# Peer-expert block behind cross-attention on 8 cores: one load for keys and context, a later load of the spread matrix, new orders

**Profiler page.** The page is one execution under the profiler, slowest core; times in us unless marked ns, Lnnn a source line. Parts: engine busy times, 40 slices in busy tenths (PEclk is TensorE's granted clock), DMA queues, the critical chain, the costliest instruction groups (busy, mean ns, idle before and its releaser), DMA issues.

```text
span 104.1 us, 1889 instructions; the slowest of 8 cores (102.4 to 104.4 us)
## 1 busy us (share of the span) xinstructions
PE 92.3 (89%) x562; PEld 61.8 (59%) x569; DVE 79.8 (77%) x299; ACT 67.2 (64%) x95; POOL 41.8 (40%) x101
## 2 busy tenths in 40 slices
PE   5904998999999999789987798899999999999991
PEld 2204656878776957555553356436853875838990
DVE  1321399895498999399899999999999749599951
ACT  3300324235676736999999999798979979794300
POOL 4261301304059699497998999000710080000000
PEclk9999999999999976999999999999999999999999
DMA  1999880000000000000000000000000000000000
GB/s 46 175 268 319 274 338 17 0 6 0 0 0 3 6 3 0 3 0 0 3 0 6 0 0 0 0 0 0 0 25 0 9 5 20 0 0 0 0 24 27
DMA packets 2425, 4.11 MB, mean 39 GB/s; under 512 B 240, under 2 KB 1776, under 8 KB 2288
## 3 DMA queue, kind: packets, MB, share of 16 engines
q1 hardware_dynamic: 1984, 3.15, 9.9%
q0 software_dynamic: 144, 0.52, 1.8%
q10 hardware_dynamic: 288, 0.33, 1.3%
HBM read 3.74 MB, written 0.26 MB: 38 GB/s over the span
## 4 chain that ended last, share of the span: by engine, by line
PE 52%; DVE 11%; POOL 10%; ACT 9%; DMA 7%; issue 7%; SPq 1%; DVEq 0%; POOLq 0%
PE psum L428 9%; PE psum L438 9%; DMA ctxT<-in_ctxT 7%; PE psum L457 7%; ACT below L592 5%; PE psum L447 4%; PE psum L418 4%; PE psum L373 3%; DVE sorted L786 3%; PE psum L359 3%; POOL sims_hl L657 2%; POOL probsT L695 2%; PE psum L349 2%; POOL cands L681 2%; DVE peak L759 2%
## 5 line engine op out<-in xcount | busy, mean ns | idle before, releaser
L592 ACT ACTIVATE below<-psum,best 128x1024 bf16<-128x1024 f32 x32 | 34.3, 1123 | 2.8 <-PE psum L428 2.5
L825 DVE SCALAR_TENSOR_TENSOR probsT<-psum,probsT 128x1024 f32<-128x1024 f32 x24 | 28.7, 1219 | 2.4 <-PE psum L438 1.2
L428 PE MATMUL psum<-spread,simsT 128*128 128x512 f32 x64 | 24.2, 476 | 0.8 <-DVE probsT L825 0.5
L438 PE MATMUL psum<-below,below_ident 128*128 128x512 bf16 x58 | 17.8, 383 | 1.5 <-ACT below L592 0.7
L695 POOL TENSOR_TENSOR probsT<-probsT,scores 128x1024 f32<-128x1024 f32 x4 | 9.5, 2371 | 16.4 <-ACT probsT L599 8.5
L428 PEld LDWEIGHTS psum<-spread,simsT 128*128 128x128 f32 x64 | 11.2, 193 | 7.7 <-DVE probsT L825 2.9
L642 POOL TENSOR_SCALAR var_eps<-mean_var 128x1 f32<-128x1 f32 x8 | 1.5, 191 | 21.7 <-DVE mean_var L717 21.6
L438 PEld LDWEIGHTS psum<-below,below_ident 128*128 128x128 bf16 x64 | 4.5, 98 | 8.5 <-ACT below L592 6.2
L284 PE MATMUL psum<-zeros 128*128 128x512 bf16 x25 | 8.8, 423 | 0.3
L418 PEld LDWEIGHTS psum<-xnT,downT 128*128 128x128 f32 x64 | 7.9, 197 | 1.2 <-DVE probsT L825 0.4
L418 PE MATMUL psum<-xnT,downT 128*128 128x128 f32 x64 | 8.2, 282 | 0.0
(11 more groups left out here) (83 smaller groups left out, 160.6 us busy)
## 6 DMA issues: line engine op xcount, KB each, us to landing
wqT<-in_wqT SPq DMA_DIRECT2D x1, 1024.0 KB, 10.8
spread<-in_spread POOLq DMA_DIRECT2D x1, 512.0 KB, 7.7
downT<-in_downT SPq DMA_DIRECT2D x1, 512.0 KB, 11.5
up<-in_up SPq DMA_DIRECT2D x1, 512.0 KB, 11.9
x_in<-in_x SPq DMA_DIRECT2D x2, 128.0 KB, 5.2
keysT<-in_keysT SPq DMA_DIRECT2D x1, 256.0 KB, 7.9
out<-y_out SPq DMA_DIRECT2D x4, 64.0 KB, 1.5
for_out<-in_for_out ACTq DMA_DIRECT2D x1, 192.0 KB, 5.8
```

Source lines behind the costliest of these rows:

```text
L428: mm = pe.matmul(ps[:, s * BANK:(s + 1) * BANK], simsT[:, t, h, :], spread[:, s * BANK:(s + 1) * BANK], start=True, stop=False, skip_group ...
L438: mm = pe.matmul(bank(b + s), below_ident[:], below[:, b // 2, s * BANK:(s + 1) * BANK], start=False, stop=True, skip_group_check=True)
L592: nc.scalar.activation(below[:, p.bank // 2, :], p.ps[:], ACT.Relu, scale=-1.0, bias=best[:, t, h, TOP - 1:TOP]).then_inc(below_ready[p.ba ...
L825: ins = nc.vector.scalar_tensor_tensor(kept(t), p.ps[:], 0.0, kept(t), ALU.max, ALU.add)
```

**Old kernel.**

| | before |
|---|---|
| time, median of 3 runs | 107.31 us (106.77 to 107.62) |
| profiled execution, its own time | 106.36 us |
| span of its slowest core, as the page has it | 104.1 us (cores 102.4 to 104.4) |
| TensorE matmul busy | 92.3 us (89%) |
| VectorE busy | 79.8 us (77%) |
| ScalarE busy | 67.2 us (64%) |
| GpSimd busy | 41.8 us (40%) |
| bytes moved by the DMA engines | 4.11 MB |

**Reference program.**

```python
# x (16, 256, 128), ctx (16, 64, 128), float32; 16 attention heads of 8
y = layernorm(x)
Q, K, V = y @ W_Q.T + b_Q, ctx @ W_K.T + b_K, ctx @ W_V.T + b_V
x = x + softmax(Q @ K.T / sqrt(8)) @ V @ W_O.T + b_O          # per head
# product-key experts: 8 heads, 2 sides of 32 keys, 1024 experts, 16 kept
z = layernorm(x)
z = z * rsqrt(mean(z * z) + 1e-5) * norm_w
sim = einsum('bthpd,hkpd->pbthk', (z @ wq).reshape(B, T, 8, 2, 128), keys)
s1, i1 = top_k(sim[0], 16); s2, i2 = top_k(sim[1], 16)
score, pick = top_k(s1[..., :, None] + s2[..., None, :], 16)  # over the 256 sums
idx = take(i1 * 32 + i2, pick)
out = x + sum_k gelu(z . expert_down[idx]) * relu(score) * expert_up[idx]
```

**Change tried.** The turned context of each core's two batches (64 columns each, no longer doubled to 128) is appended to the columns of for_kv, and the separate load of ctxT goes. The value projection, which had the doubled context as its weights, is now two matmuls into the two halves of the partitions. for_out is issued by SyncE behind x and ahead of the keys, no longer by ScalarE. GpSimd issues the load of spread at a later place in its order, after a wait for keysT and wqT. x and out are read and written with token 2p+t on partition p, in place of token 128t+p. There is one more warm-up, the counts in `KEEP_WARM` are others (33 in all in place of 26), and all bank places, the orders of all engines, and which heads ScalarE keeps are new.

```diff
@@ -43,11 +43,11 @@
 CANDS = 2 * NK + sum(ni * nj for _, ni, _, nj in RECTS)
 
 
-ACT_HEADS = ((1, 4), (1, 4), (1, 4), (1, 4))
+ACT_HEADS = ((1, 5), (1, 5), (1, 5), (1, 5))
 
 DVE_HEADS = tuple(tuple(h for h in range(RH) if h not in a) for a in ACT_HEADS)
 
-DVE_LAST = (3, 7, 3, 7)
+DVE_LAST = (4, 6, 2, 3)
 
 OUT_ORDER = (0, 1, 2, 3)
 
...
@@ -57,7 +57,8 @@
 COL_BK = COL_WV + D
 COL_HEAD_MASK = COL_BK + 1
 COL_PAIR_MASK = COL_HEAD_MASK + GROUP
-FOR_KV = COL_PAIR_MASK + 2
+COL_CTX = COL_PAIR_MASK + 2
+FOR_KV = COL_CTX + BATCHES * CTX
 COL_EYE = 0
 COL_WQ = COL_EYE + P
 COL_BQ = COL_WQ + D
...
@@ -68,12 +69,13 @@
 COL_BO = COL_BV + D
 FOR_OUT = COL_BO + D
 
-WARM_UPS = 7
+WARM_UPS = 8
 
 KEEP_WARM = {
-    ('kv', 0): 2, ('norm', 2): 1, ('norm', 3): 1, ('pairs', 0, 0): 3, ('pairs', 0, 3): 2, ('pairs', 0, 7): 1,
-    ('pairs', 1, 1): 3, ('pairs', 1, 6): 1, ('pairs', 3, 5): 2, ('proj', 2): 1, ('q', 0): 1, ('scores', 0, 0): 1,
-    ('scores', 1, 0): 2, ('sims', 3): 1, ('simsT', 1, 1): 3, ('y', 2): 1,
+    ('folded',): 1, ('hidden', 0): 1, ('kv', 1): 3, ('norm', 3): 2, ('pairs', 0, 0): 4, ('pairs', 0, 1): 1,
+    ('pairs', 0, 4): 1, ('pairs', 0, 5): 2, ('pairs', 1, 0): 1, ('pairs', 1, 1): 2, ('pairs', 1, 5): 1,
+    ('pairs', 1, 6): 1, ('pairs', 1, 7): 2, ('pairs', 2, 1): 1, ('pairs', 3, 1): 2, ('proj', 3): 1, ('q', 1): 1,
+    ('sims', 1): 1, ('simsT', 1, 1): 3, ('simsT', 2, 1): 1, ('y', 2): 1,
 }
 
 SLOTS = BANKS // 2
...
@@ -81,45 +83,45 @@
 
 PLACES = {}
 PLACES.update({("kv", *at): b for at, b in {
-    (0,): 0, (1,): 2}.items()})
-PLACES["folded",] = 4
-PLACES["sim_w",] = 0
+    (0,): 2, (1,): 0}.items()})
+PLACES["folded",] = 5
...
-def xattn_peer_kernel(nc, x, for_kv_in, ctxT_in, for_q_in, for_out_in, wqT_in, keysT_in, downT_in, up_in, spread_in, out):
+def xattn_peer_kernel(nc, x, for_kv_in, for_q_in, for_out_in, wqT_in, keysT_in, downT_in, up_in, spread_in, out):
...
         pair_mask = for_kv[:, COL_PAIR_MASK:COL_PAIR_MASK + 2]
+        ctxT = for_kv[:, COL_CTX:COL_CTX + BATCHES * CTX].rearrange("p (b k) -> p b k", k=CTX)
         for_q = sb("for_q", [P, FOR_Q])
         ident = for_q[:, COL_EYE:COL_EYE + P]
         wqryT = for_q[:, COL_WQ:COL_WQ + D]
...
 
         x_in = sb("x_in", [P, TILES, D])
-        ctxT = sb("ctxT", [P, BATCHES, P])
...
@@ -217,17 +219,16 @@
 
         x_loaded = sems("x_loaded", BATCHES)
         for_kv_loaded = sem("for_kv_loaded")
-        ctx_loaded = sem("ctx_loaded")
         for_q_loaded = sem("for_q_loaded")
         for_out_loaded = sem("for_out_loaded")
         routing_loaded = sem("routing_loaded")
-        spread_loaded = sem("spread_loaded")
         down_loaded = sem("down_loaded")
         up_loaded = sem("up_loaded")
         out_stored = sem("out_stored")
 
         zeros_ready = sem("zeros_ready")
         idents_ready = sem("idents_ready")
+        spread_loaded = sem("spread_loaded")
         bq_ready = sem("bq_ready")
         v_ready = sem("v_ready")
 
 
-        x_v = x.rearrange("b (t p) d -> b p t d", p=P)
-        out_v = out.rearrange("b (t p) d -> (b t) p d", p=P)
+        x_v = x.rearrange("b (p t) d -> b p t d", t=BATCH_TILES)
+        out_v = out.rearrange("b (p t) d -> b t p d", t=BATCH_TILES)
 
...
@@ -322,9 +323,10 @@
             def project_kv(b):
                 ps = claim("kv", b)
                 pe.wait_ge(for_kv_loaded, 16)
-                pe.wait_ge(ctx_loaded, 16)
-                pe.matmul(ps[:, 0:CTX], wkT, ctxT[:, b, 0:CTX], start=True, stop=True)
-                give(pe.matmul(ps[:, CTX:CTX + D], ctxT[:, b, :], wvT, start=True, stop=True), "kv", b)
+                pe.matmul(ps[:, 0:CTX], wkT, ctxT[:, b, :], start=True, stop=True)
+                for half in range(2):
+                    mm = pe.matmul(ps[half * CTX:(half + 1) * CTX, CTX:CTX + D], ctxT[:, b, :], wvT, start=True, stop=True)
+                give(mm, "kv", b)
 
             def turn_y(t):
                 ps = claim("y", t)
@@ -462,26 +464,26 @@
 
             masks = [0] * SLOTS
 
-            warm_up(); project_kv(0); turn_y(1); turn_y(0); project_q(0); project_kv(1); score(0); project_q(1)
-            turn_y(2); score(1); turn_scores(0, 0); turn_scores(0, 1); project_q(2); attend(0, 0); attend(0, 1)
-            turn_scores(1, 0); score(2); fold_keys(0); turn_attn(0); turn_scores(1, 1); fold_keys(1); project_out(0)
-            attend(1, 0); fold_keys(2); fold_keys(3); turn_y(3); attend(1, 1); project_q(3); turn_norm(0)
-            turn_folded(); turn_attn(1); score(3); turn_scores(2, 1); project_out(1); turn_scores(2, 0)
-            similarities(0); attend(2, 0); turn_norm(1); attend(2, 1); similarities(1); turn_scores(3, 0)
-            turn_attn(2); turn_sims(0, 1); turn_scores(3, 1); turn_sims(0, 0); project_out(2); attend(3, 0)
-            attend(3, 1); turn_norm(2); pair(0, 4); turn_attn(3); similarities(2); pair(0, 1); hidden(0)
...
+            warm_up(); project_kv(1); turn_y(0); project_kv(0); turn_y(1); project_q(0); project_q(1); score(0)
+            turn_y(2); score(1); turn_scores(0, 0); fold_keys(0); fold_keys(1); fold_keys(2); turn_scores(0, 1)
+            attend(0, 0); project_q(2); attend(0, 1); turn_scores(1, 1); turn_scores(1, 0); turn_attn(0); score(2)
+            project_out(0); turn_y(3); attend(1, 0); fold_keys(3); project_q(3); attend(1, 1); turn_folded(); score(3)
+            turn_attn(1); turn_norm(0); turn_scores(2, 0); project_out(1); similarities(0); turn_scores(2, 1)
+            attend(2, 0); turn_scores(3, 0); attend(2, 1); turn_sims(0, 1); turn_scores(3, 1); turn_attn(2)
+            turn_norm(1); turn_sims(0, 0); project_out(2); attend(3, 0); similarities(1); attend(3, 1); pair(0, 1)
+            pair(0, 5); turn_sims(1, 1); lower(0, 1); lower(0, 5); turn_attn(3); turn_sims(1, 0); project_out(3)
...
 
         def product(engine, *name):
 
@@ -503,24 +505,23 @@
         def _(sp):
             sp.dma_start(x_in[:, 0:BATCH_TILES, :], x_v[0]).then_inc(x_loaded[0], 16)
             sp.dma_start(for_kv[:], for_kv_in).then_inc(for_kv_loaded, 16)
-            sp.dma_start(ctxT[:], ctxT_in).then_inc(ctx_loaded, 16)
             for b in range(1, BATCHES):
                 tiles = slice(b * BATCH_TILES, (b + 1) * BATCH_TILES)
                 sp.dma_start(x_in[:, tiles, :], x_v[b]).then_inc(x_loaded[b], 16)
+            sp.dma_start(for_out[:], for_out_in).then_inc(for_out_loaded, 16)
             sp.dma_start(keysT[:], keysT_in).then_inc(routing_loaded, 16)
             sp.dma_start(wqT[:], wqT_in).then_inc(routing_loaded, 16)
             sp.dma_start(downT[:], downT_in).then_inc(down_loaded, 16)
             sp.dma_start(up[:], up_in).then_inc(up_loaded, 16)
             for t in OUT_ORDER:
                 was_drained(sp, "out", t)
-                sp.dma_start(out_v[t], y_out[:, t, :]).then_inc(out_stored, 16)
+                sp.dma_start(out_v[t // BATCH_TILES, t % BATCH_TILES], y_out[:, t, :]).then_inc(out_stored, 16)
             sp.wait_ge(out_stored, 16 * TILES)
 
         @block.scalar
         def _(act):
             def load():
                 act.dma_start(for_q[:], for_q_in).then_inc(for_q_loaded, 16)
-                act.dma_start(for_out[:], for_out_in).then_inc(for_out_loaded, 16)
 
             def set_up():
                 act.wait_ge(for_q_loaded, 16)
@@ -599,20 +600,20 @@
                 nc.scalar.activation(kept_more(t, n) if n else kept(t), p.ps[:], ACT.Relu).then_inc(p.done, 1)
 
             load()
-            set_up(); copy_y(0); copy_q(0); copy_y(1); copy_q(1); copy_y(2); exps(0, 0); exps(0, 1); copy_q(2)
-            exps(1, 0); copy_attn(0); exps(1, 1); copy_y(3); copy_folded(); copy_x1(0); copy_q(3); copy_attn(1)
-            copy_sim_w(); copy_norm(0); exps(2, 1); exps(2, 0); copy_high(0); copy_sims(0); copy_norm(1); copy_high(1)
-            copy_sims(1); copy_attn(2); exps(3, 0); copy_simsT(0, 0); exps(3, 1); copy_simsT(0, 1); copy_x1(1)
-            copy_norm(2); copy_x1(2); copy_attn(3); copy_high(2); copy_sims(2); find_below(0, 1); gelu(0)
-            find_below(0, 4); copy_simsT(1, 0); keep(0, 1); keep(0, 4); copy_simsT(1, 1); copy_x1(3); copy_norm(3)
-            find_below(0, 0); find_below(0, 7); find_below(1, 1); copy_sims(3); copy_high(3); copy_simsT(2, 0)
-            copy_simsT(2, 1); keep(1, 1); find_below(1, 4); find_below(0, 2); find_below(0, 6); keep(1, 4)
...
+            copy_y(0); set_up(); copy_y(1); copy_q(0); copy_q(1); copy_y(2); exps(0, 0); exps(0, 1); copy_q(2)
+            exps(1, 1); copy_attn(0); exps(1, 0); copy_y(3); copy_folded(); copy_q(3); copy_sim_w(); copy_attn(1)
+            copy_norm(0); exps(2, 0); copy_high(0); copy_sims(0); exps(2, 1); exps(3, 0); copy_simsT(0, 1)
+            copy_attn(2); exps(3, 1); copy_x1(0); copy_norm(1); copy_simsT(0, 0); copy_high(1); copy_sims(1)
+            copy_x1(1); find_below(0, 1); find_below(0, 5); keep(0, 1); copy_attn(3); keep(0, 5); copy_simsT(1, 0)
```

(102 more changed lines are left out.)

18 lines of the change are left out of this document (3 added, 15 removed), and 6 rows, old and new, of the table PLACES.

**After the run.** Faster: a run takes 5.7% less time than it did.

| | before | after |
|---|---|---|
| time, median of 4 runs each | 107.04 us (106.15 to 107.62) | 101.15 us (100.62 to 106.06) |
| ratio, with its 95% interval | | 0.943 (0.931 to 0.956) |
| profiled execution, its own time | 106.36 us | 101.09 us |
| span of its slowest core | 104.1 us on the page, 104.4 us in the timelines | 99.2 us (cores 97.2 to 99.2) |

The kernel is faster by 5.9 us in the medians. In some executions of a kernel one or more cores have TensorE's clock at half for some microseconds longer than in others; the ratios leave such executions out, and where too few were left no ratio is given.

What follows compares the result with a forecast made beforehand. The prediction took first loads to bound the kernel up to 9.9 us, then almost wholly TensorE. Its terms, -2.9 +0.3 +0.9 minus 0.3, gave about -2.0 us: 105.2 us, range 103.4 to 107.3.

Steps and rivals of the forecast that it cites:

- Earlier landing of for_kv: At the start: for_kv with ctx lands at 6.5 to 7.5 us, so TensorE starts 2.4 to 3.4 us sooner; term -2.9.
- That fillers buy nothing, as the granted clock is 1.00: In the three 20 us stretches read: granted clock 1.00, so fillers gain nothing; seven more keep-warm matmuls counted as added work.
- Given back by for_out: At the start: for_out stands third behind x on the queue, and scores wait for value blocks needing it; +0.3 us.
- more fillers: On TensorE: seven more keep-warm and two more value matmuls, up to 2.8 us, perhaps two thirds absorbed by waits; +0.9.
- better packing: Closing term of the sum, place not given: better packing takes off 0.3 us.
- the fold of the keys need not wait: At the start: keys and wqT come sooner too, so the fold need not wait; no size given.
- The strongest way to a slower end: Fillers and new pair order open waits between TensorE, ScalarE, VectorE: 4 us back, 109.0 us; slower by over 1%: 0.10.

**Why the prediction was wrong.**

It forecast a gain of about 2 us, 105.2 us with a range of 103.4 to 107.3; measured were 101.15 us, 5.9 us less than before. The direction and the place, TensorE's first loads, were right, the size was not. Two of its steps failed: the gain at the start was put too small, and the matmuls on zeros (fillers) were counted as pure cost because the recorded clock was 1.00.

**The main cause of the measured outcome.** What TensorE's first products wait for lands sooner, and fillers keep TensorE at work until then, so its chain up to the first sort (the start of the choice of experts) starts sooner and runs at full rate through the first attention scores. In the medians over the cores the first real matmul moved from 9.25 to 5.50 us, the first scores from 13.14 to 8.72 and the first sort from 30.40 to 26.07, 4.3 us; from there to the end the kernel takes 72.56 us before and 72.22 after, 0.3 us less. On the slowest cores, which set the time, the sort moved 4.9 us, from 31.88 to 26.99; with the 0.3 us that is 5.2 of the 5.3 us between the two profiled executions. Both parts of the cause were tried by themselves. With the old loads and old orders, 15 more fillers through the wait for the context took the time to a ratio of 0.979, 2.3 us. With everything new but no filler ahead of the real work, the ratio was 0.961, about 4.2 us. The product of the two is 0.941, about the whole, 0.943. And of what is new in the second, the loads matter: with the new loads and all old orders and filler counts the first sort started at 26.20 us, with the old loads and all new orders and counts at 30.55.

**Earlier landing of for_kv, forecast to start TensorE 2.4 to 3.4 us sooner.** It started 4.4 us sooner on the slowest cores (9.92 to 5.52 us) and 3.75 in the medians. The forecast had for_kv with the context land at 6.5 to 7.5 us, sized from spread's 512 KB at the 192 GB/s of all queues together. It landed at about 4.2 us on the slowest core (issued at 1.16 us, 3.0 us to landing), and fillers covered the rest: without them TensorE's real work started at 4.39 us in the median. Which queue carries what matters beside the bytes: with for_out issued on ScalarE's queue again, for_kv landed 5.3 to 6.6 us after its issue on four of eight cores. With spread issued first again, for_kv still landed after 3.5 us, and it was for_out that landed 8.4 us after its issue in place of 5.5. So the forecast had named the wrong transfer as spread's victim. And with the context, not doubled, in a load of its own behind for_kv, the kernel was as fast as after (ratio 0.942).

**That fillers buy nothing, as the granted clock is 1.00.** This is the step whose mechanism failed. The row was right as read, but it did not tell the rate. In the kernel before, a 512-column filler took 0.63 us behind the first real matmul, in the kernel after 0.39; the first eight scores matmuls took 1.24 us and 0.71 us. TensorE had idled 4.72 us ahead of its real work, and worked at the lower of its two levels, 1.2 of 2.4 GHz by the durations, until about 16 us. Another core of the same execution does show it in the grant: a clock of 0.50 from 8 to 16 us. The Trainium skill states in "TensorE: Matmul & The Clock Gate", section "Part 1: The HAM clock gate (the "warmup" mystery)", that the throttled state is the default and activity releases it, and warns that the recorded clock events have been unreliable; by that rule a TensorE left idle ahead of its first real work begins it at the lower rate. The trace agrees: with the wait filled, the filler behind it took 0.38 us and the time fell by 2.3 us; on the two cores where the fillers ended 1.6 and 1.7 us before the landing, the scores matmuls took 1.24 us again. The full rate is not kept everywhere after the change either: on four of its eight cores the grant is 0.50 for some 3 to 4 us between 11 and 15.5 us, and they sort first at 26.6 to 27.0 us where the other four do at 25.0 to 25.5. The slowest core is one of the four, so I estimate from these starts that about 1.5 us is still lost there.

**Given back by for_out, 0.3 us, and by more fillers, 0.9 us.** The scores do wait for for_out now: GpSimd's bv_pairs, which goes into the value blocks, waits 2.00 us for it, and TensorE idles 0.51 us for these blocks right ahead of the scores. But the scores start 3.2 us behind the first real matmul in place of 3.9, since that matmul chain is quicker. The added fillers cost nothing that can be seen in the whole: TensorE's keep-warm time rose from 8.8 to 11.2 us, and the part behind the first sort became 0.3 us shorter all the same, which is the 0.3 us that was forecast for better packing. What they cost by themselves was not measured. That the fold of the keys need not wait was not quite so: its first weight load waits 0.6 us for wqT on the slowest core.

**The strongest way to a slower end, new waits from the new orders,** did not come. With the old loads and the new orders the kernel took 107.13 us in the median against 106.67, with the same 72.22 us from the sort to the end as after. What they bring beyond the 0.3 us comes only together with the new loads, and the traces point to the eleven fillers ahead of real work in place of nine: with the new loads and the old orders the kernel took 105.02 us in the median and 103.14 at best, and of two of its cores with the first real matmul at 4.92 and 5.00 us, the one whose first scores matmuls took 0.71 us ended at 98.4 us, the one with 1.24 us at 101.0.

What stays open: TensorE used to wait for ctxT, which landed 6.7 to 8.0 us after its issue on the eight cores, and how that is shared between its own 128 KB behind for_kv, for_out's queue and spread is not known, since the doubled context was never put back, and the other two only each alone; how much of the gap between the kernel with new loads and old orders and the kernel after is the two missing fillers, since these were not changed by themselves; and why the clock falls at 11 to 12 us on four of the cores after and not on the others.

**What to carry to other kernels.**

Read TensorE's rate from the durations of equal matmuls early in the kernel, not from the clock row alone; where it idles ahead of its first real work, matmuls on zeros that last up to the landing can be worth a microsecond or two (2.3 and 1.6 us here). Order the first loads by who waits for them, and put nothing big beside what is needed first on another queue: a load that nobody needs for 30 us, as spread here, belongs behind the ones that gate the first products. And where everything behind a milestone takes the same time in each version, as here 72.2 to 72.6 us behind the first sort, measure changes by that milestone.

**What the runs showed of the hardware.**

- The recorded grant can be 1.00 while matmuls take twice their time: with the matmuls on zeros ahead of real work left out, all eight cores had a recorded clock of 1.000, and yet the first eight scores matmuls took 1.24 us (1.23 on one) on all of them in place of 0.71.
- A short delay is amplified: with for_out on ScalarE's queue, TensorE's real work 1.6 us later (6.55 for 4.98 us) ended a core's span 4.8 us later (101.8 for 97.0), with TensorE at half rate on the later core.
- Fillers that end too soon can be lost: seventeen of them that ended 1.6 us before the first real matmul left the scores matmuls at 1.24 us, while on a core where they lasted up to it these took 0.71 us.
- for_kv and for_out, issued at the same time on two queues, landed within 0.4 us of each other (5.3 and 5.7 us after their issues); on one queue, issued 0.9 us apart, they landed 3.4 us apart (at 4.2 and 7.6 us).
